# A graph-network layer with two pairs of sum buffers, and the own products moved behind the last second products of a block

## The diff under test

The buffers of sums shrink from three pairs to two: relation 2 uses the pair of relation 0, and the own operand stays in the pair of relation 1. A new pair `u_hi1`, `u_lo1` serves the second layer, and a few startup tiles change places. On TensorE the last second product comes directly before two own tiles of the next block, then follow the second half of the aggregate, the remaining own tiles and product 0. On VectorE the evacuation and the output statistics come ahead of the second half of that sum, and the row statistics ahead of `hidden(b + 1, 0)`. ScalarE follows the same order. GpSimd writes the degrees of a block directly behind a gather's issue.

```diff
--- before.py
+++ after.py
@@ -398,18 +398,17 @@
                 pick = sb("pick", [EP, EJ, 2, SLOTS], F32, at)
             with ExitStack() as at:
                 ranks = sb("ranks", [EP, W, EJ], F32, at)
+            g0, g1 = ((half(f"g_hi{i}"), half(f"g_lo{i}")) for i in range(2))
+            g_hi, g_lo = zip(g0, g1, g0)
+            ht = sb("ht0", [128, KC, BN], F32, layer0)
+            with ExitStack() as at:
+                gcn, dense = sb("gcn", [128, KC, D], F32, at), sb("dense_first", [128, KC, D], F32, at)
             with ExitStack() as at:
                 hot_p, hot_q = sb("hot_p", [EP, EJ, P], BF16, at), sb("hot_q", [EP, EJ, NB * J], BF16, at)
-            g0 = half("g_hi0"), half("g_lo0")
             with ExitStack() as at:
                 dense_hi, (dense_whole, dense_lo) = (
                     sb("dense_hi", [128, KC, D], F32R, at), low_in_place("dense", [128, KC, D], at))
-            g1 = half("g_hi1"), half("g_lo1")
-            ht = sb("ht0", [128, KC, BN], F32, layer0)
-            with ExitStack() as at:
-                gcn, dense = sb("gcn", [128, KC, D], F32, at), sb("dense_first", [128, KC, D], F32, at)
-            g2 = half("g_hi2"), half("g_lo2")
-            g_hi, g_lo = [g0[0], g1[0], g2[0]], [g0[1], g1[1], g2[1]]
+            u1 = half("u_hi1"), half("u_lo1")
             hid_hi = [sb(f"hid_hi{i}", [128, BN], F32R, layer0) for i in range(2)]
             hid_lo = [sb(f"hid_lo{i}", [128, BN], F32R, layer0) for i in range(2)]
             index = sb("index0", [128, 1], I32, layer0)
@@ -426,8 +425,8 @@
             hid_bank = [layer0.enter_context(nc.psum_tensor(f"hid_bank{i}", [128, 512], F32)) for i in range(2)]
             sum_bank = [layer0.enter_context(nc.psum_tensor(f"sum_bank{i}", [128, 512], F32)) for i in range(2)]
 
-            late_hi, late_lo = ([g[0][:, c, :] for c in range(KC)] for g in (g_hi, g_lo))
-            u_hi, u_lo = g_hi[1:], g_lo[1:]
+            late_hi, late_lo = ([g[:, c, :] for c in range(KC)] for g in g1)
+            u_hi, u_lo = zip(g0, u1)
             u_bank = [*sum_bank, *hid_bank]
             p_rank, p_cols, p_count, p_slots = (out_bank[i][:, k:k + n] for i, k, n in ((0, 0, W), (1, 0, 64), (0, 64, W), (1, 128, 2 * W)))
             p_bias, p_fuse, p_deg = hid_bank, out_bank[2:], sum_bank[0]
@@ -582,7 +581,7 @@
                                 pool.wait_ge(slots_stored, 16 * (k + 1))
                                 pool.sem_inc(tables_free, 1)
 
-                    def gather(w, first=False):
+                    def gather(w, first=False, degrees_of=None):
 
                         pool.wait_ge(rows.ready, w + 1)
                         pool.wait_ge(more.done, KC * (rounds * w) + 1)
@@ -595,6 +594,8 @@
                                                 bounds_check=last_row, oob_is_err=False).then_inc(rows.gathered, 16)
                         if first:
                             store_rounds()
+                        if degrees_of is not None:
+                            degrees(degrees_of)
                         more.on_gpsimd(pool, rounds, w, (g_ready, KC * (w + 1)), last_row)
 
                     def residual(b):
@@ -615,8 +616,7 @@
                     with pool.Fori(0, NB - 1) as b:
                         gather(R * b + 2)
                         residual(b)
-                        gather(R * b + 3)
-                        degrees(b)
+                        gather(R * b + 3, degrees_of=b)
                         gather(R * b + 4)
                     gather(R * NB - 1)
                     residual(NB - 1)
@@ -725,7 +725,7 @@
                             act.wait_ge(gt_stored, 16)
                         if more_blocks:
                             nodes.root_on_scalar(act, b + 1)
-                        summed(R * b + 2, 2, 0, (z_done, STEPS * b + 1))
+                        summed(R * b + 2, 2, 0, (z_done, STEPS * b + KC))
                         hidden(b, 5)
                         summed(R * b + 2, 2, 1, None)
                         if more_blocks:
@@ -749,11 +749,9 @@
                         hidden(b, 10, not more_blocks)
                         if more_blocks:
                             transposed(b + 1, 1)
-                            summed(R * (b + 1), 0, 0, (z_done, STEPS * b + KC))
                         hidden(b, 11, not more_blocks)
                         if more_blocks:
-                            summed(R * (b + 1), 0, 1, None)
-                            more.on_scalar(act, rounds, R * (b + 1), sum_bank, g_hi[0])
+                            summed(R * (b + 1), 0, 0, (z_done, STEPS * (b + 1)))
                         else:
                             act.wait_ge(fuse_in, 32)
                             act.activation(gt_hi[:, :, :], gt_whole[:, :, :], ACT.Copy).then_inc(fuse_high, 1)
@@ -761,8 +759,11 @@
                             own1(0, 0, 0)
                         outs.root_on_scalar(act, b)
                         if more_blocks:
+                            summed(R * (b + 1), 0, 1, None)
+                            more.on_scalar(act, rounds, R * (b + 1), sum_bank, g_hi[0])
+                            rows.stats_on_scalar(act, R * (b + 1) + 1)
                             hidden(b + 1, 0)
-                            rows.on_scalar(act, R * (b + 1) + 1)
+                            rows.split_on_scalar(act, R * (b + 1) + 1)
 
                     def own1(b, turn, place, tiles=J):
 
@@ -875,10 +876,16 @@
                                 .then_inc(self_ready, 1)
 
                     def summed(w, r, half):
+                        summed_add(w, half)
+                        summed_low(w, r, half)
+
+                    def summed_add(w, half):
                         for c in (2 * half, 2 * half + 1):
                             bank = sum_bank[c % 2][:, 0:BN]
                             dve.wait_ge(agg_done, 2 * w + half + 1)
                             dve.tensor_tensor(bank, bank, ht[:, c, :], ALU.add).then_inc(agg_added, 1)
+
+                    def summed_low(w, r, half):
                         for c in (2 * half, 2 * half + 1):
                             dve.wait_ge(g_high, KC * w + c + 1)
                             dve.tensor_tensor(g_lo[r][:, c, :], sum_bank[c % 2][:, 0:BN],
@@ -972,16 +979,17 @@
                         hidden(b, 10, not more_blocks)
                         if more_blocks:
                             transposed(b + 1, 1)
-                            summed(R * (b + 1), 0, 0)
+                            summed_add(R * (b + 1), 0)
                         hidden(b, 11, not more_blocks)
                         if more_blocks:
+                            evacuate(b)
+                            summed_low(R * (b + 1), 0, 0)
+                            dve.wait_ge(evacuated, J * (b + 1) + J)
+                            outs.on_vector(dve, b, res)
                             summed(R * (b + 1), 0, 1)
                             more.on_vector(dve, rounds, R * (b + 1), sum_bank, g_hi[0], g_lo[0])
-                            evacuate(b)
-                            dve.wait_ge(evacuated, J * (b + 1) + J)
-                            outs.on_vector(dve, b, res)
+                            stats(R * (b + 1) + 1)
                             hidden(b + 1, 0)
-                            stats(R * (b + 1) + 1)
                             rows.split_on_vector(dve, R * (b + 1) + 1)
                         else:
                             outs.on_vector(dve, b, res, evacuate_late(b))
@@ -1242,11 +1250,12 @@
                         aggregate(w + 3, 0, (g_ready, KC * (w + 3)))
                         first(b, 11)
                         second(b, 10)
+                        second(b, 11)
+                        own(b + 1, range(2), False)
                         aggregate(w + 3, 1, (g_ready, KC * (w + 3) + 2))
                         more.on_tensor(pe, rounds, w + 3, sum_bank)
-                        second(b, 11)
+                        own(b + 1, range(2, tiles))
                         first(b + 1, 0, cols=cols)
-                        own(b + 1, range(tiles))
 
                     def last(b):
 
```

## The program it belongs to

```python
h = relu(layernorm(x))
out = h @ W_self + b_self
for r in range(3):
    agg = segment_sum(h[src] * (edge_type == r), dst)
    out += relu((h + agg) @ W1[r] + b1[r]) @ W2[r] + b2[r]
x = x + out
```

## Baseline

| | before |
|---|---|
| median of 3 runs | 1977.36 us (1974.93 to 1977.44) |
| profiled execution | 1978.45 us, its span 1976.9 us |
| TensorE busy (matmul) | 1943.1 us, 98% |
| VectorE busy | 1408.0 us, 71% |
| ScalarE busy | 840.6 us, 43% |
| GpSimd busy | 357.1 us, 18% |
| granted TensorE clock, mean | 0.996 of full speed |

### Profiler output for the unedited kernel

The page is one execution under the profiler, slowest core; times in us unless marked ns, Lnnn a source line. Parts: engine busy times, 40 slices in busy tenths (PEclk is TensorE's granted clock), DMA queues, the critical chain, the costliest instruction groups (busy, mean ns, idle before and its releaser), DMA issues.

```text
span 1976.9 us, 26702 instructions
## 1 busy us (share of the span) xinstructions
PE 1943.1 (98%) x8592; PEld 1578.3 (80%) x8592; DVE 1408.0 (71%) x2771; ACT 840.6 (43%) x1408; POOL 357.1 (18%) x385
## 2 busy tenths in 40 slices
PE   7899999999999999999999999999999998999999
PEld 5678888888888888888888888888888887888887
DVE  6886676766767767667676676776767775878886
ACT  4434343343433434434334343343433445566553
POOL 1101101011010110110101101011010013755552
PEclk9999999999999999999999999999999999999999
DMA  4301202012021010110201201102011014355553
GB/s 178 115 15 61 72 7 71 32 42 71 7 72 66 14 69 6 71 70 8 72 23 52 72 7 72 44 30 72 9 71 59 8 42 157 129 188 172 174 164 115
DMA packets 67830, 137.36 MB, mean 69 GB/s; under 512 B 7227, under 2 KB 7243, under 8 KB 67424
## 3 DMA queue, kind: packets, MB, share of 16 engines
q1 hardware_dynamic: 58038, 115.34, 16.4%
q0 software_dynamic: 9600, 20.59, 3.5%
q10 hardware_dynamic: 42, 0.02, 0.0%
HBM read 104.76 MB, written 42.17 MB: 74 GB/s over the span
## 4 chain that ended last, share of the span: by engine, by line
PE 94%; DVE 3%; ACT 1%; DMA 0%; issue 0%; SPq 0%; POOL 0%; DVEq 0%; POOLq 0%; ACTq 0%
PE out_bank L273 18%; PE out_bank L275 18%; PE out_bank L274 18%; PE hid_bank L273 11%; PE hid_bank L275 11%; PE hid_bank L274 11%; PE sum_bank L1150 3%; PE sum_bank L1283 1%; PE hid_bank L1283 1%; PE sum_bank L1276 1%; PE hid_bank L1276 1%; DVE w_lo L382 1%; PE out_bank L1312 1%; DVE ht L866 0%; DMA h<-in_x 0%
## 5 line engine op out<-in xcount | busy, mean ns | idle before, releaser
L273 PE MATMUL hid_bank<-g_hi,w_hi 128*128 128x512 f32 (+1 forms) x960 | 376.4, 392 | 2.9 <-issue 1.8
L273 PE MATMUL out_bank<-w_hi,hid_hi 128*128 128x512 f32 x936 | 370.9, 396 | 5.4 <-DVE hid_lo L892 3.4
L275 PE MATMUL hid_bank<-g_hi,w_lo 128*128 128x512 f32 (+1 forms) x960 | 373.6, 389 | 0.0
L274 PE MATMUL hid_bank<-g_lo,w_hi 128*128 128x512 f32 (+1 forms) x960 | 372.9, 388 | 0.0
L275 PE MATMUL out_bank<-w_hi,hid_lo 128*128 128x512 f32 x936 | 369.8, 395 | 0.0
L274 PE MATMUL out_bank<-w_lo,hid_hi 128*128 128x512 f32 x936 | 368.3, 393 | 0.0
L892 DVE TENSOR_TENSOR hid_lo<-hid_bank,hid_hi 128x512 fp32r<-128x512 f32 x236 | 162.9, 690 | 266.5 <-ACT hid_hi L706 265.3
L702 ACT ACTIVATE hid_bank<-hid_bank,b_col 128x512 f32<-128x512 f32 x240 | 157.0, 654 | 250.5 <-PE hid_bank L275 250.5
L696 ACT ACTIVATE g_hi<-sum_bank 128x512 fp32r<-128x512 f32 x240 | 143.3, 598 | 273.8 <-DVE sum_bank L881 273.8
L273 PE MATMUL out_bank<-ws_hi,g_hi 128*128 128x512 f32 x632 | 247.4, 391 | 3.3 <-DVE g_lo L1000 2.6
L275 PE MATMUL out_bank<-ws_hi,g_lo 128*128 128x512 f32 x632 | 247.7, 392 | 0.0
(11 more groups left out here) (193 smaller groups left out, 2443.3 us busy)
## 6 DMA issues: line engine op xcount, KB each, us to landing
mid<-res SPq DMA_DIRECT2D x19, 1032.0 KB, 4.3
res<-mid SPq DMA_DIRECT2D x19, 1032.0 KB, 6.1
h<-in_x SPq DMA_DIRECT2D x19, 1024.0 KB, 8.2
res<-in_x SPq DMA_DIRECT2D x19, 1024.0 KB, 5.4
out<-res SPq DMA_DIRECT2D x19, 1024.0 KB, 4.7
w_whole<-in_L_gnn_W SPq DMA_DIRECT2D x6, 1024.0 KB, 13.6
dense_first<-in_L_gnn_W_dense SPq DMA_DIRECT2D x1, 1024.0 KB, 7.7
ws_whole<-in_L_gnn_W_self SPq DMA_DIRECT2D x1, 1024.0 KB, 9.9
```

Of the source, the lines that this page charges most:

```text
L273: pe.matmul(bank, s_hi, m_hi, start=start, stop=False)
L274: pe.matmul(bank, s_hi, m_lo, start=False, stop=False)
L275: return pe.matmul(bank, s_lo, m_hi, start=False, stop=stop)
```

## Timing with the edit

New time over old: 0.998, so close to no change.

| | before | after |
|---|---|---|
| median | 1977.47 us (1974.34 to 1982.22, 12 runs) | 1974.87 us (1971.81 to 1976.92, 12 runs) |
| profiled execution | 1978.45 us, span 1976.9 us | 1975.86 us, span 1974.3 us |
| TensorE busy | 1943.1 us | 1939.1 us |
| granted TensorE clock, mean | 0.996 | 0.994 |

The ratio after to before is 0.998, with a 95% interval of 0.9971 to 0.999: faster by about 0.2%. The medians are 2.6 us apart (0.13%), the means of the 12 runs 3.4 us (0.17%). The forecast was 1973.5 us.

What follows compares the result with a forecast made beforehand. The prediction took TensorE to bound the first layer, with only waits to win. From 1977.4 us, 18 edges save 5.4 us and the last edge costs 1.5 us, giving 1973.5 us, range 1971.0 to 1977.0.

Steps and rivals of the forecast that it cites:

- no matmul is saved, so only waits can be won: TensorE, first layer: no matmul is removed, added or shortened, so only waits can be won; 34 us idle in all.
- the sum would be ready in time: Middle block: VectorE completes the next block's sum near 12.7 us; TensorE asks for it near 14.3.
- The activation of product 0: Middle block: hidden activation takes about 2.3 us and fits behind product 1, 2.8 us.
- each edge would give 0.30 us: Block edges, first layer: TensorE's 0.30 us loss before product 0 goes; eighteen edges give 5.4 us.
- the last edge pays 1.5 us: Edge before the 272-column block: one own tile covers the sum, TensorE waits 1.2 us, activation is hidden less; costs 1.5 us.
- The other side: Every block: VectorE's longer queue delays product 0 or the second product behind it; 6.9 us more, 1984 us; slower: 0.07.
- The sum: Whole kernel: 1977.4 - 5.4 + 1.5 = 1973.5 us.
- the two outcomes: Whole kernel time: faster by over 0.2%, chance 0.48; within 0.2%, chance 0.45.

## Afterwards

### Why the prediction was right, and where its terms were off

**The main cause.** TensorE bounds the first layer, and once per block it stood still because the first product of the next block (product 0) needs all of that block's first sum, which VectorE completed 0.13 us before TensorE went on. The change puts 24 own matmuls (5.46 us) between the second half of the aggregate and that product. The block falls from 80.745 to 80.54 us, TensorE is busy for all 1288.64 us of 16 blocks, and 18 blocks give 3.6 us. With the new order alone, and the three old pairs of buffers, the block takes 80.54 us too and the ratio to before is 0.9984 (0.9975 to 0.9994); with the buffers alone it takes 80.77 us. With the same order but one own tile (12 matmuls) behind the aggregate in place of two, the wait returns and the block takes 80.87 us.

**That no matmul is saved, so only waits can be won** was right: both traces have 5570 recorded matmuls in 16 blocks.

**That the sum would be ready in time though VectorE now evacuates and takes the output statistics first** was right. The forecast had the sum ready 12.7 us after the start of the last second products and asked for at 14.3; the trace has 12.1 (712.53 - 700.41) and 14.2. The activation of product 0 has only product 1 (2.8 us) to hide behind, and it fitted, as forecast: TensorE does not stop there in a middle block.

**That each edge would give 0.30 us, 5.4 us in all,** is the term that was off. The gap was read rightly: behind the last second product and product 0 the matmuls fall back to their usual spacing, and averaged over 16 blocks that gives 0.28 us. But 0.06 us comes back in the own products: the 48 of a block take 10.95 us in place of 10.89. Most of it lies in the first twelve (2.77 us in place of 2.72), the rest beside the aggregate that now splits them, and the other matmuls of the block add some 0.02. What is left is 0.20 us a block, 3.6 us in all. The forecast took the spacing of every other matmul as fixed. What slows those first own matmuls stays open. VectorE's subtraction of the low parts is not it, as moving that ahead of the evacuation left them as they were. The evacuation overlaps them too and was not moved, but it is not needed for it: one block in the trace before has the same slow first twelve, and there the evacuation had ended ahead of them (last section).

**That the last edge pays 1.5 us** was right in kind and nearly in size: 1.33 us. The next block has three tiles, so one own tile covers the sum, and product 1 on 272 columns (1.5 us) can't hide an activation of about 2.3 us. The wait ahead of product 0 was 0.7 us and not 1.2, as VectorE was some 0.6 us earlier than forecast; the second products waited 0.7 us for the activation. With VectorE's subtraction of the low parts moved ahead of the evacuation, which freed VectorE 1.1 us earlier, that edge cost 0.79 us.

**The other side,** by which VectorE's longer queue makes product 0 wait in every block, did not come: in a middle block the sum was ready 2.1 us before TensorE asked for it. With one own tile less behind the aggregate the wait was there.

**The sum.** From the traces: 3.6 - 1.3 = 2.3 us won; the medians say 2.6, the forecast 3.9. The direction and the order of size held. The gain of 0.1 to 0.2% lies at the border between the two outcomes, over and within 0.2%, that were given chances of 0.48 and 0.45. That the time fell within 1971.0 to 1977.0 us says little for the mechanism, as a gain of 0.5 us would have done so too; the length of the block says more, and there the term was half too large (5.4 us for 3.6), of which the last edge, put 0.2 us too dear, hides a little.

### What to carry to other kernels

When the engine that bounds a loop has nothing left but a short wait at its edge, look for work of the same engine that needs nothing of the late result and put it behind the step that feeds the result; its length must exceed the whole chain through the other engines (here 2.9 us: 2.73 us was too short and 5.46 enough). Measure such a gain over a whole block and not at the gap alone, as the moved work may run at another spacing. Check the edge blocks by themselves: a shorter last block has less cover and can give back a third of the gain (here 1.3 of 3.6 us).

### What the runs showed of the hardware

A stop of TensorE costs more than the stop. With one tile of cover, product 0 started 0.26 us late and its second matmul then took 0.32 us to start in place of 0.23, so the block lost 0.33 us. The same pair, 0.43 and 0.33 us, stood in the kernel before.

Matmuls of one shape have two spacings at the same granted clock of 1.00. In the kernel before, own products start 0.227 us apart (10.89 us for 48), first and second products 0.232 us (2.78 us for 12). VectorE and ScalarE at work in the PSUM banks, where TensorE puts its results, do not explain it: in the timeline before, the matmuls with neither of them at work in PSUM average the same 0.232 and 0.227 us. Nor does the kind of product alone: own products can have the wider spacing. Two blocks of the kernel before, the usual case and the one exception in 16, each from its first own product to the thirteenth, and VectorE at the second:

```profile
706.93 0.39 PE L273 MATMUL out_bank<-ws_hi,g_hi 128*128 128x512 f32 x1
...
709.65 0.39 PE L273 MATMUL out_bank<-ws_hi,g_hi 128*128 128x512 f32 x1
```

```profile
626.16 0.40 PE L273 MATMUL out_bank<-ws_hi,g_hi 128*128 128x512 f32 x1
...
628.92 0.39 PE L273 MATMUL out_bank<-ws_hi,g_hi 128*128 128x512 f32 x1
```

```profile
623.05 2.47 DVE L917 TENSOR_TENSOR res<-res,out_bank 128x512 f32<-128x512 f32 x4
625.56 2.48 DVE L225 BATCH_NORM_STATS2 outs_stat<-res 128x6 f32<-128x512 f32 x4
```

The first twelve take 2.72 us in the one and 2.76 in the other, nearly the changed kernel's 2.77, though the evacuation has ended at 625.52 and the statistics behind it touch no bank. The cause stays open. The Trainium skill, page "TensorE: Matmul & The Clock Gate", section "Back-to-back issue gap", has about 216 ns for an isolated matmul of 512 columns and about 131 ns in a sustained stream with weight loads; the trace has neither, and its 227 to 232 ns are what holds here.

What separates executions of one kernel by some microseconds is, where it could be seen, the granted clock after a wait. In the trace before, TensorE waited 2.11 us for the last block's low part and then ran nine matmuls some 0.43 us apart; after the same wait in the trace of the changed kernel they are 0.23 us apart. TensorE in the timeline before, then after:

```profile
1641.89 0.58 PE L273 MATMUL out_bank<-w_hi,g_hi 128*128 128x512 f32 x1 [2.11 <-DVE g_lo L892]
...
1643.12 0.63 PE L273 MATMUL out_bank<-w_hi,g_hi 128*128 128x512 f32 x1
1643.55 0.63 PE L274 MATMUL out_bank<-w_lo,g_hi 128*128 128x512 f32 x1
```

```profile
1640.89 0.50 PE L273 MATMUL out_bank<-w_hi,g_hi 128*128 128x512 f32 x1 [2.11 <-DVE g_lo L899]
...
1641.70 0.40 PE L273 MATMUL out_bank<-w_hi,g_hi 128*128 128x512 f32 x1
1641.93 0.39 PE L274 MATMUL out_bank<-w_lo,g_hi 128*128 128x512 f32 x1
```

The windows view of before, then of after:

```profile
34.00:64.00 30.00, 25.81 (x102) 20.16 (x103) 21.39 (x40) 13.22 (x20) 4.23 (x7) 0.94 0.42 147
64.00:119.20 55.20, 44.19 (x196) 34.08 (x194) 46.17 (x74) 23.94 (x36) 7.77 (x3) 0.97 0.08 30
...
1641.80:1646.30 4.50, 4.41 (x12) 3.53 (x13) 2.33 (x2) 4.50 (x5) 0.00 (x0) 0.62 0.02 4
```

```profile
34.00:64.00 30.00, 25.93 (x99) 20.21 (x100) 20.56 (x39) 12.94 (x19) 4.07 (x7) 0.89 0.44 147
64.00:120.57 56.57, 45.85 (x198) 35.62 (x197) 47.55 (x75) 24.09 (x37) 7.75 (x3) 0.94 0.09 29
1640.80:1643.80 3.00, 2.91 (x13) 2.38 (x14) 1.82 (x2) 3.00 (x3) 0.00 (x0) 1.00 0.02 5
```

A stretch at 0.62 is a mix of the two levels, 1.2 GHz for most of it and 2.4 GHz behind it; it made 12 matmuls take 4.46 us in place of 2.90, which is the 1.6 us by which the trace before is longer behind the first layer's last blocks. In the start the trace of the changed kernel has the lower clock (0.89 and 0.94 where before has 0.94 and 0.97), and is 1.3 us longer there. The waits there differ in length too, so the 1.3 us is not shown to be the clock's alone. The Trainium skill, page "TensorE: Matmul & The Clock Gate", section "What's actually happening", says that the throttled state is the default and that activity releases it; these rows agree, as each dip stands in the start or behind a wait, and no dip stands in the 16 blocks at 1.00. So a change of 2 us in a span of 1975 us is read from the blocks at full clock, and not from two single spans: three traces with the new order and two tiles behind the aggregate have 80.54 us a block, within 0.01 us, while their spans are 1973.1 to 1974.5 us.
